# Cross-attention with mixture of experts: down-products three units behind, and a split of the activations one unit behind

### What does this kernel compute?

```python
# x (8, 128, 128), ctx (8, 128, 128), f32; 16 heads of 64
x = x + cross_attention(layernorm(x), ctx, ctx)      # causal, with Wq, Wk, Wv, Wo, bo
h = layernorm(x)                                     # 1024 tokens of 128
logits = h @ gate_w.T                                # 16 experts
sel = top_k(logits + expert_bias, 4)
g = zeros.at[sel].add(softmax(logits[sel]))
routed = sum(g[:, e] * ((silu(h @ w1[e].T) * (h @ w3[e].T)) @ w2[e].T) for e in range(16))
shared = (silu(h @ sw1.T) * (h @ sw3.T)) @ sw2.T
out = x + shared + routed
```

### What was edited?

The activations get four places instead of two, unit k's at [k % 4 // 2, k % 2] of memory that was there already. TensorE does the down-product of unit k-3 after the up-products of unit k, where it did that of unit k-2, and in the first units the down-products move later as well. VectorE multiplies unit k and then subtracts for unit k-1, where it subtracted for unit k. The split of new weights into a freed slot follows the later down-product, and at the end ScalarE rounds the last unit before it copies the first half of the output. PSUM banks, Silu's and the gated places stay at two.

```diff
+    ACTS, LAG = 4, 3
...
             def acts_high_part(k):
                 act.wait_ge(acts_made, k + 1)
-                if k >= 2:
-                    act.wait_ge(y_added, k - 1)
-                nc.scalar.activation(acts_h[:, 0, k % 2, :], acts_ps[k % 2][:], ACT.Copy).then_inc(acts_high, 1)
+                if k >= ACTS:
+                    act.wait_ge(y_added, k - ACTS + 1)
+                nc.scalar.activation(acts_h[:, k % ACTS // 2, k % 2, :], acts_ps[k % 2][:], ACT.Copy).then_inc(acts_high, 1)
...
             for k in range(3, WORK_UNITS - 2):
-                e, n = UNIT_ORDER[k - 2]
+                e, n = UNIT_ORDER[k - LAG]
                 if n == 1 and e + SLOTS <= E:
                     w_high_of(e + SLOTS)
                 acts_high_part(k)
                 silu_of(k + 2)
             acts_high_part(WORK_UNITS - 2)
+            acts_high_part(WORK_UNITS - 1)
             out_part(0)
-            acts_high_part(WORK_UNITS - 1)
             out_part(1)
...
-            for k in range(1, WORK_UNITS):
+            make_acts(1)
+            for k in range(2, WORK_UNITS):
                 make_acts(k)
-                acts_low_part(k)
-                freed, last_half = UNIT_ORDER[max(k - 2, 0)]
+                acts_low_part(k - 1)
+                freed, last_half = UNIT_ORDER[max(k - LAG, 0)]
                 if last_half == 1 and freed + SLOTS <= E:
                     w_low_part(freed + SLOTS)
+            acts_low_part(WORK_UNITS - 1)
...
             open_y(7, 8)
-            down(0)
             pe.wait_ge(logits_taken, 2)
             up_h3(1)
             pe.wait_ge(ln2_low, 3)
             up_h1(2)
             up_h3(2)
             up_h1(3)
-            down(1)
+            down(0)
             up_h3(3)
             up_h1(4)
-            down(2)
+            down(1)
             pe.wait_ge(silu_done, 4)
             turn_gates(1)
...
             for k in range(5, WORK_UNITS):
                 up_h1(k)
                 up_h3(k)
-                down(k - 2)
-            for k in range(WORK_UNITS - 2, WORK_UNITS):
+                down(k - LAG)
+            for k in range(WORK_UNITS - LAG, WORK_UNITS):
                 down(k)
```

More of the change, by code:

```diff
@@ L847, in acts_low_part @@
                 dve.wait_ge(acts_high, k + 1)
-                nc.vector.tensor_tensor(acts_l[:, 0, k % 2, :], acts_ps[k % 2][:], f32(acts_h[:, 0, k % 2, :]), ALU.subtract).then_inc(acts_low, 1)
+                nc.vector.tensor_tensor(acts_l[:, k % ACTS // 2, k % 2, :], acts_ps[k % 2][:], f32(acts_h[:, k % ACTS // 2, k % 2, :]), ALU.subtract).then_inc(acts_low, 1)
             def w_low_part(e):
@@ L1046, in down @@
                 pe.wait_ge(acts_high, k + 1)
-                nc.tensor.matmul(y_ps[n][:], w_h[:, e % SLOTS, 2, :], acts_h[:, 0, k % 2, :], start=False, stop=False, skip_group_check=True)
-                nc.tensor.matmul(y_ps[n][:], w_l[:, e % SLOTS, 2, :], acts_h[:, 0, k % 2, :], start=False, stop=False, skip_group_check=True)
+                nc.tensor.matmul(y_ps[n][:], w_h[:, e % SLOTS, 2, :], acts_h[:, k % ACTS // 2, k % 2, :], start=False, stop=False, skip_group_check=True)
+                nc.tensor.matmul(y_ps[n][:], w_l[:, e % SLOTS, 2, :], acts_h[:, k % ACTS // 2, k % 2, :], start=False, stop=False, skip_group_check=True)
                 pe.wait_ge(acts_low, k + 1)
-                nc.tensor.matmul(y_ps[n][:], w_h[:, e % SLOTS, 2, :], acts_l[:, 0, k % 2, :], start=False, stop=e == E,
+                nc.tensor.matmul(y_ps[n][:], w_h[:, e % SLOTS, 2, :], acts_l[:, k % ACTS // 2, k % 2, :], start=False, stop=e == E,
                                  skip_group_check=True).then_inc(y_added, 1)
```

### Where does the old version spend its time?

The page is one execution under the profiler, slowest core; times in us unless marked ns, Lnnn a source line. Parts: engine busy times, 40 slices in busy tenths (PEclk is TensorE's granted clock), DMA queues, the critical chain, the costliest instruction groups (busy, mean ns, idle before and its releaser), DMA issues.

```text
span 228.6 us, 4218 instructions
## 1 busy us (share of the span) xinstructions
PE 209.9 (92%) x1198; PEld 176.2 (77%) x1198; DVE 151.0 (66%) x592; ACT 154.1 (67%) x445; POOL 104.9 (46%) x110
## 2 busy tenths in 40 slices
PE   6689699999999999999999999569996999999993
PEld 5678489999999999999999987447773777777761
DVE  4669966456584565835657898864578767667662
ACT  3268587978969789687897977356472664765662
POOL 6638513233332333332437472224663667676660
PEclk9999999999999999999999999979999999999997
DMA  5960096000000000000000000501962243341002
GB/s 161 235 192 4 3 336 247 3 0 1 0 0 0 0 0 0 0 0 0 0 1 4 1 3 10 179 0 42 290 235 94 91 127 119 114 129 59 0 0 92
DMA packets 11758, 15.85 MB, mean 69 GB/s; under 512 B 1088, under 2 KB 6720, under 8 KB 11744
## 3 DMA queue, kind: packets, MB, share of 16 engines
q1 hardware_dynamic: 11600, 15.55, 22.4%
q10 hardware_dynamic: 144, 0.13, 0.2%
HBM read 15.09 MB, written 0.59 MB: 69 GB/s over the span
## 4 chain that ended last, share of the span: by engine, by line
PE 58%; DVE 20%; issue 7%; DMA 6%; ACT 5%; POOL 2%; SPq 0%; DVEq 0%; POOLq 0%
PE bank L877 9%; PE bank L930 9%; PE bank L878 9%; PE bank L879 9%; PE bank L948 9%; PE bank L938 5%; DMA w_raw<-wo 4%; DVE bank L844 3%; PE bank L1050 3%; ACT b_h L514 3%; PE bank L1047 2%; PE bank L1048 2%; DVE probs L619 2%; DVE normed L570 2%; DVE wk_hl L853 2%
## 5 line engine op out<-in xcount | busy, mean ns | idle before, releaser
L317 POOL TENSOR_TENSOR probs<-probs,row_inv 128x512 f32<-128x512 f32 x32 | 33.3, 1041 | 62.1 <-DVE row_inv L628 62.1
L370 POOL TENSOR_TENSOR gated<-silu,k_sb 128x512 f32<-128x512 f32 x32 | 44.3, 1385 | 37.9 <-ACT silu L508 31.4
L407 ACT ACTIVATE probs<-probs,row_min 128x128 f32<-128x128 f32 x128 | 49.5, 395 | 0.0
L877 PE MATMUL bank<-normed_h,wq_hl 128*128 128x512 f32 (+2 forms) x100 | 40.4, 404 | 1.9 <-DVE bank L844 1.9
L848 DVE TENSOR_TENSOR b_l<-bank,b_h 128x512 fp32r<-128x512 f32 x34 | 23.5, 691 | 24.1 <-ACT b_h L514 24.1
L514 ACT ACTIVATE b_h<-bank 128x512 fp32r<-128x512 f32 x34 | 20.3, 597 | 27.3 <-DVE bank L844 26.6
L878 PE MATMUL bank<-normed_l,wq_hl 128*128 128x512 f32 (+2 forms) x100 | 36.4, 364 | 0.0
L619 DVE CUSTOM_DVE_ANT_0 probs<-bank,bias 128x128 f32<-128x128 f32 x128 | 29.5, 286 | 8.8 <-issue 5.9
L948 PE MATMUL bank<-u,probs_t 128*128 128x128 f32 x256 | 33.8, 275 | 0.0
L930 PE MATMUL bank<-k_sb,q_sb 128*128 128x256 f32 x128 | 33.1, 381 | 0.3 <-DVE k_sb L602 0.3
L948 PEld LDWEIGHTS bank<-u,probs_t 128*128 128x128 f32 x256 | 32.0, 192 | 0.5
(11 more groups left out here) (124 smaller groups left out, 385.7 us busy)
## 6 DMA issues: line engine op xcount, KB each, us to landing
k_sb<-gates_scratch SPq DMA_DIRECT2D x32, 256.0 KB, 3.3
w_raw<-experts SPq DMA_DIRECT2D x1, 3264.0 KB, 11.7
w_raw<-wq SPq DMA_DIRECT2D x2, 256.0 KB, 4.8
w_raw<-wk SPq DMA_DIRECT2D x2, 256.0 KB, 6.0
w_raw<-wv_t SPq DMA_DIRECT2D x1, 512.0 KB, 6.5
w_raw<-wo SPq DMA_DIRECT2D x2, 256.0 KB, 7.2
out_t<-out_sb SPq DMA_DIRECT2D x2, 256.0 KB, 2.0
x_sb<-x SPq DMA_DIRECT2D x1, 384.0 KB, 7.4
```

The costliest lines, as they stand in the source:

```text
L317: nc.gpsimd.tensor_tensor(at, at, over(row_inv[:, s % 2], T), ALU.mult).then_inc(probs_ready, 1)
L370: nc.gpsimd.tensor_tensor(gated[:, k % 2, :], silu[:, k % 2, :], gates_all[:, e % AHEAD, n, :], ALU.mult).then_inc(gated_done, 1)
L407: last = nc.scalar.activation(at, at, ACT.Exp, scale=-1.0, bias=row_min[:, s % 2, h:h + 1], accum_out=row_sum[:, s % 2, h:h + 1])
L877: nc.tensor.matmul(out, w_hi, m_hi, start=start, stop=False)
```

### How long did it take before?

| | |
|---|---|
| time, median of 3 runs | 231.21 us (230.57 to 232.2) |
| profiled execution: its time, its span | 230.4 us, 228.6 us |
| mean granted clock of TensorE | 0.987 of full speed |
| PE (TensorE) busy | 209.9 us, 92% |
| DVE (VectorE) busy | 151.0 us, 66% |
| ACT (ScalarE) busy | 154.1 us, 67% |
| POOL (GpSimd) busy | 104.9 us, 46% |

### What was expected?

The loop between VectorE and ScalarE was taken as the bound, TensorE as the next. About 5 us of loop excess, 0.7 at the start and 0.3 at the end, less 0.8, gave 231.2 - 5.2 = 226.0 us, range 224.3 to 228.4.

### What happened to the run time?

The kernel now needs 2.9% less time.

The changed kernel takes 224.32 us (median of 4 runs, 223.8 to 225.21), against 230.94 us before on the same chip (median of 4): ratio 0.9708, 95% interval 0.9659 to 0.9758. It is faster by 2.9%, 6.6 us (5.6 to 7.9 us by the interval); 5.2 us were forecast, and 224.32 us lies at the lower end of the range of 224.3 to 228.4 us.

A forecast was written before the change was run, and what follows sets the result against it.

The forecast's parts named there:

- this loop: Expert stage: VectorE multiplies, waits for ScalarE's rounding, subtracts, then multiplies the next unit; 4.39 us a pair against TensorE's 4.1.
- the rounding in VectorE's turn: Expert stage: taking ScalarE's rounding out of VectorE's turn leaves VectorE 3.0 to 4.1 us a pair, so TensorE becomes the bound.
- The start: First units: TensorE stands 3.30 us until unit 1 is rounded; needing only its multiplication, work begins 0.7 us sooner.
- The loop's excess: 29 units after the gates' turn: 0.15 us a unit saved in the steady part, some 2 us more where weight subtractions are dense; about 5 us.
- The 0.8 us taken back: Deducted from the 6.0 us gain for leftover stalls where weight subtractions are dense and output stores starting almost together.
- The 0.3 us given for the end: End: unit 33 was multiplied 2 us after its up-product; now gating alone should hold it, about 0.3 us less.
- The feared way out: Expert stage: weight subtractions all take 1.64 us against GpSimd, ScalarE delays the next Silu; period stays 4.4 us, time 230.5 us.

### Why was the prediction right in its direction and short in its size?

**The main cause.** A unit here is one expert and half of the tokens. Before, VectorE's turn was longer than TensorE's work. A turn was multiply, wait for the rounding, subtract, 1.96 us, and every second unit a weight subtraction of 0.55 us on top, whose end overlaps the next start: 4.39 us a pair, where TensorE's 18 matmuls need 4.08. The change takes the wait out of the turn (idle time ahead of the subtraction: 24.1 us before, 0.1 after) and gives the down-product a third unit of lag (unit k-3 after the up-products of unit k), so that a subtraction done later holds nobody up. The pair then ran at 4.08 us, TensorE's pace, with 0.52 us of it left idle on VectorE. The kernel went from 230.94 to 224.32 us. The forecast named this loop as the bound and TensorE as the next one, and both hold. It gave 5.2 us of gain; 6.6 were measured, and the interval of 5.6 to 7.9 us does not hold 5.2.

**What the forecast said of the rounding alone.** It put the loop down to the rounding in VectorE's turn, though its 4.39 us a pair held a weight subtraction too. The rounding is half of it. With the kernel before and all of its rounding waits, but the weight subtractions cut to one column, the pair took 4.08 us or less and the kernel 225.43 us. The wait alone made a turn of 1.96 us, under TensorE's 2.04; it was wait and weight subtraction together that exceeded it. Removing either one brings the pair to TensorE's pace, the wait only together with the third unit of lag.

**The two halves of the change need each other.** The forecast summed the gain as if VectorE's order brought it. With everything of the change but VectorE's new order the kernel took 236.81 us; with VectorE's new order and four places, but TensorE's and ScalarE's order of before (a lag of two), it took 236.41 us. Both are 2.3 to 2.4% slower than before. In the first, GpSimd's multiplication began 0.07 or 0.08 us ahead of the eight weight subtractions of the steady part, which then took 1.62 to 1.64 us instead of 0.55, in a turn without slack: 5.48 us a pair. With the subtraction cut to one column in the same kernel it took 224.43 us. In the second, with a pair of 4.88 us, the down-product's third matmul waited for a subtraction that stood behind the weights' and the next unit's multiplication; this is read from its trace, and no further run tested it.

**The start, the term that was mis-sized.** The forecast gave 0.7 us for TensorE's earlier start after its wait of 3.3 us. The gain of the first units was 1.6 us, measured at unit 6, and with the old order of the first units put back alone the kernel took 226.82 us, and unit 33 was multiplied 1.9 us later. The earlier start is in the trace: TensorE goes on 10.2 us after the multiplication of unit 0 and not 10.9. But what counted was the turn of the second half's gates (four small matmuls), after which they travel through DRAM to GpSimd. Before and after:

```profile
155.07 0.60 PE L1019 MATMUL bank<-ident,route 128*16 128x128 f32 x4
...
154.12 1.05 PE L1022 MATMUL bank<-ident,route 128*16 128x128 f32 x4
```

Counted from unit 0's multiplication (139.65 and 140.72), this turn starts 2.0 us earlier: 0.7 for the earlier start, 0.7 because it no longer stands behind the down-product of unit 2, and 0.6 because the nine matmuls that still stand before it took 3.2 us and not 3.8. The turn itself took 0.45 us longer. GpSimd gets these gates 20.0 us after unit 0's multiplication and not 21.6, and it stood waiting for them both times (1.92 and 1.94 us). That the gates carry the gain follows from the delays' agreement; the gates' turn was not moved by itself.

**The loop's excess, a little under its forecast.** The forecast was about 5 us for the units after the gates' turn, 0.15 a unit in the steady part and some 2 where weight subtractions are dense. From unit 6 on the trace shows 0.64 us in units 7 and 8, 1.73 us in units 9 to 12, 2.52 us in the 16 after them (0.16 a unit), and -0.15 us in the last five, 4.7 us in all. The last units have no weight subtractions; there the old loop took 1.96 us a unit, while the changed kernel ran at TensorE's 2.04, and so VectorE made up part of its delay.

**The 0.8 us taken back.** The forecast held back 0.8 us for stalls where weight subtractions are dense and for the two output stores, which it had starting almost together. One stall of 1.10 us did come (TensorE at 169.74, behind a weight subtraction), but the 1.7 us of those units are counted with it inside. The stores started 1.4 us apart and cost nothing: 5.66 us from the last multiplication to the end before, 5.70 after. The 0.3 us given for the end was there (2.53 and 2.27 us from the last up-product's start to its multiplication), inside the 4.7. So the sum would have been 1.6 + 4.7 = 6.3 us, near the 6.6 us between the medians. Against it, the forecast was 0.9 us short at the start, and 0.2 us short in the rest, 5.0 + 0.3 - 0.8 = 4.5 us.

**The feared way out.** The forecast priced the case that each weight subtraction meets GpSimd's multiplication at 230.5 us. From unit 9 on each one did meet it, eleven in all, 0.94 to 1.34 us instead of 0.55 (1.15 us in the steady part), but had slack to do so: VectorE still waited 0.52 us a pair.

In these traces the one of the two that starts second waits for the other to end. The weight subtraction, whose two inputs are in SBUF, takes 0.55 us alone or ahead and 1.64 us when 0.07 us behind, and the activations' subtraction, which reads one input from PSUM, takes 0.67 to 0.69 us beside GpSimd's multiplication. The Trainium skill, "SBUF — State Buffer", section "SBUF: two separate sides", describes a port pair that VectorE and GpSimd share as an exclusive lock: the instruction that starts first holds it to its end, and a VectorE instruction counts when both of its inputs are in SBUF, against a GpSimd instruction that reads SBUF. These traces agree.

### What carries over to other kernels?

When two engines pass work back and forth, add up one engine's whole turn, with its waits and with the odd jobs that it does every second time, and compare it with the bound that would come next; a wait that can be hidden matters only if that sum exceeds it. Software pipelining may have to be moved at both ends: a result made one step later wants its consumer one step later, and here either half alone was slower than neither. Look at what sends data on a long round trip (here the gates, some 6 us from TensorE through DRAM to GpSimd) when the order of the first units changes.

### What did the runs show of the hardware that was not expected?

A lead of less than 0.1 us decides who waits. VectorE's weight subtraction 0.08 us ahead of GpSimd's multiplication: 0.55 and 1.62 us; 0.07 us behind it: 1.64 and 1.30 us. GpSimd loses 0.3 us in the one case, VectorE 1.1 us in the other. The wait is for the whole of the other instruction: in the changed kernel the subtraction starts 0.36 to 0.78 us behind GpSimd's multiplication, takes 1.34 to 0.94 us, and always ends 0.40 to 0.42 us after it.

```profile
171.42 1.29 POOL L371 TENSOR_TENSOR gated<-silu,k_sb 128x512 f32<-128x512 f32 x1 [2.15 <-ACT silu L509]
171.78 1.34 DVE L854 TENSOR_TENSOR wk_hl<-w_raw,wq_hl 128x384 fp32r<-128x384 f32 x1 [0.90 <-ACT wq_hl L521]
...
173.47 1.30 POOL L371 TENSOR_TENSOR gated<-silu,k_sb 128x512 f32<-128x512 f32 x1 [0.76 <-ACT silu L509]
174.25 0.94 DVE L854 TENSOR_TENSOR wk_hl<-w_raw,wq_hl 128x384 fp32r<-128x384 f32 x1
```

In the kernel before, the steady part had the cheap order throughout, and only two subtractions, at 170.95 and 174.46, took 1.63 and 1.64 us; the later one ended at 176.10, and TensorE, idle for 0.98 us, started again at 176.76 once unit 11 was multiplied. A change elsewhere, with VectorE's order left as it was (down-products three units behind and later in the first units, four places), tipped all of the steady part to the dear order and cost 1.1 us a pair.
